# Attention steps taken in pairs on TensorE, with the filler matmuls split into halves of 64 array columns

## What was changed

`by_columns` does a matmul as two halves of 64 columns of the array, that is 64 output partitions each. The projection chunks within the attention, the gate matmul and the output projection within the attention use it; transposes and the expert layer's matmuls stay whole. The loop over steps goes by two: scores i, the key sums of steps i-3 and i-2, the fillers of i and i+1, and then scores i+1, so that they stand right ahead of scores i+2. Scores i still wait for sigmoid i-2, in two separate waits.

```diff
@@ -625,6 +625,13 @@
                                  xs[:, 128 * j:128 * (j + 1)], ident[:])
             mm.then_inc(done, 1)
 
+
+        def by_columns(ps, lhsT, rhs, start, stop):
+            for h in range(2):
+                mm = t.matmul(ps[64 * h:64 * h + 64, :], lhsT[:, 64 * h:64 * h + 64], rhs,
+                              start=start, stop=stop)
+            return mm
+
         def ffn_h_mm(k, ps, dc):
             xs = half(xaT, k)
             return t.matmul(ps, xs[:, 128 * dc:128 * (dc + 1)],
@@ -876,10 +883,10 @@
                     t.wait_ge(pr.sq, n - 3)
             c = CHUNKS[n][1] + (2 if kind == "B" else 0)
             for dc in part:
-                mm = t.matmul(chunk_ps(n),
-                              W_[:, 1024 * dc + 128 * hp:1024 * dc + 128 * (hp + 1)],
-                              fmA[:, T * dc + 512 * c:T * dc + 512 * (c + 1)],
-                              start=(dc == 0), stop=(dc == DC - 1))
+                mm = (t.matmul if n < PRE else by_columns)(
+                    chunk_ps(n), W_[:, 1024 * dc + 128 * hp:1024 * dc + 128 * (hp + 1)],
+                    fmA[:, T * dc + 512 * c:T * dc + 512 * (c + 1)],
+                    start=(dc == 0), stop=(dc == DC - 1))
             if part[-1] == DC - 1:
                 mm.then_inc(pr.pj, 1)
 
@@ -1030,36 +1037,30 @@
                 t.wait_ge(ffD.we, min(b - 16, KIN))
             if b > 16 + KIN:
                 t.wait_ge(ffD.oe, 2 * KIN)
-            t.matmul(pP2[:, 512:1024], gq2rep[:], act2[:, q0:q0 + 512],
-                     start=True, stop=True).then_inc(at.gm, 1)
+            by_columns(pP2[:, 512:1024], gq2rep, act2[:, q0:q0 + 512],
+                       start=True, stop=True).then_inc(at.gm, 1)
 
         def wo_mm(f, j, ps):
             tc, nn = f // 2, f % 2
             if j < HP:
-                return t.matmul(ps, colT[:, T * j + 128 * tc:T * j + 128 * (tc + 1)],
-                                Wb1[:, 1024 * j + 512 * nn:1024 * j + 512 * (nn + 1)],
-                                start=(j == 0), stop=False)
-            return t.matmul(ps, ones_row[0:1, 0:128], brow[0:1, 512 * nn:512 * (nn + 1)],
-                            start=False, stop=True)
+                return (by_columns if tc < KIN else t.matmul)(
+                    ps, colT[:, T * j + 128 * tc:T * j + 128 * (tc + 1)],
+                    Wb1[:, 1024 * j + 512 * nn:1024 * j + 512 * (nn + 1)],
+                    start=(j == 0), stop=False)
+            return (by_columns if tc < KIN else t.matmul)(
+                ps, ones_row[0:1, 0:128], brow[0:1, 512 * nn:512 * (nn + 1)],
+                start=False, stop=True)
 
         t.wait_ge(ffB.oe, TC)
         t.wait_ge(pr.sq, PRE)
-        for i in range(32 * TC + 2):
-            if i >= 2:
-                t.wait_ge(at.sg, i - 1)
-            if i < 32 * TC:
-                scores(i)
-            if i >= 2 and (i - 2) % (2 * TC) == 0 and i < 2 * TC * HP:
-                t.wait_ge(pr.vs, i // (2 * TC) + 1)
-            if i >= 2:
-                key_sums(i - 2)
+        def fill(i):
             b, sc = i // TC, i % TC
-            if sc == 11 and b < 32:
+            if sc == 11:
                 gate_q(b)
             if b <= 16:
                 kq_step(i)
-            if b < 16 or b == 32:
-                continue
+            if b < 16:
+                return
             w, k = b - 16, b - 17
 
             if w < KIN and sc in (3, 8):
@@ -1104,6 +1105,25 @@
                     ffn_o_mm(k, pP2[:, 512:1024], 1).then_inc(ffD.om, 1)
 
 
+
+        for i in range(0, 32 * TC + 4, 2):
+            if i >= 2:
+                t.wait_ge(at.sg, min(i - 1, 32 * TC))
+            if i < 32 * TC:
+                scores(i)
+            for e in (i - 3, i - 2):
+                if 0 <= e < 32 * TC:
+                    if e % (2 * TC) == 0 and e < 2 * TC * HP:
+                        t.wait_ge(pr.vs, e // (2 * TC) + 1)
+                    key_sums(e)
+            if i < 32 * TC:
+                fill(i)
+                fill(i + 1)
+                if i >= 2:
+                    t.wait_ge(at.sg, i)
+                scores(i + 1)
+
+
         def wo_tile(w):
             for f in (2 * w, 2 * w + 1):
                 if w >= KIN + 2:
```

## The program it belongs to

```python
q = _l2norm(split_heads(x_norm @ Wq))
k = _l2norm(split_heads(x_norm @ Wk))
v = split_heads(x @ Wv)
align = jnp.einsum('bhtd,bhsd->bhts', q, k)
resonance = jax.nn.sigmoid((align - THRESH) * SHARP)
gate_q = jnp.einsum('bhtd,d->bht', q, gq)
gate_k = jnp.einsum('bhsd,d->bhs', k, gk)
modulation = resonance * gate_q[..., :, None] * gate_k[..., None, :]
collapse = jnp.einsum('bhts,bhsd->bhtd', modulation, v)
collapse = collapse.transpose(0, 2, 1, 3).reshape(B, T, D)
return collapse @ Wo + bo
```

## Baseline

| what | value |
|---|---|
| median of 3 runs | 1073.87 us (1071.93 to 1074.4) |
| the profiled execution: its time, its span on the slowest core | 1072.47 us, 1070.8 us |
| busy over the span: PE, ACT, DVE, POOL | 87%, 64%, 38%, 32% |
| sigmoids (L1550) | 512, mean 1036 ns, 42.8 us and 42.5 us idle before those of pA and of pB |
| steps begun from 500 to 750 us, and from 750 to 1000 us | 220 and 228 |
| one block in the output stage, first scores to first scores (802.42 to 820.85 us) | 18.43 us |
| granted clock of TensorE from 460 to 1000 us | 1.00 |

### Profiler output for the unedited kernel

How to read it: one execution, slowest core, us unless ns; L and a number is a source line. 1 busy time by engine, 2 the same in 40 slices (tenths; PEclk the granted TensorE clock), 3 DMA queues, 4 the chain that set the end, 5 groups by cost and what they waited for, 6 DMA issues and landing times.

```text
span 1070.8 us, 17578 instructions; the slowest of 8 cores (1064.6 to 1070.8 us)
## 1 busy us (share of the span) xinstructions
PE 932.3 (87%) x5622; PEld 361.5 (34%) x5622; DVE 402.7 (38%) x763; ACT 681.8 (64%) x736; POOL 337.7 (32%) x407
## 2 busy tenths in 40 slices
PE   4489959578888878799999999999999999998885
PEld 2254534234444434223232322222233333332222
DVE  5733010255555540333333333332343444433125
ACT  4630012134545445588888888889888888889952
POOL 3334000245456543665446645442000000000000
PEclk9999979879999999899999999999999999999997
DMA  7798038003544430330221044131112121111011
GB/s 216 169 165 42 1 84 182 20 24 107 151 135 118 123 122 14 78 82 22 60 61 41 26 92 103 41 97 45 40 40 80 41 79 40 74 46 40 1 60 79
DMA packets 35405, 81.38 MB, mean 76 GB/s; under 512 B 13555, under 2 KB 14067, under 8 KB 34294
## 3 DMA queue, kind: packets, MB, share of 16 engines
q1 hardware_dynamic: 19142, 68.70, 21.7%
q0 software_dynamic: 16176, 11.57, 8.3%
HBM read 73.72 MB, written 17.57 MB: 85 GB/s over the span
## 4 chain that ended last, share of the span: by engine, by line
PE 61%; ACT 12%; issue 7%; DVE 6%; POOL 5%; DMA 4%; DVEq 4%; SPq 0%; ACTq 0%; POOLq 0%
PE pP L1015 11%; ACT xt L1550 10%; PE pP L879 9%; PE pA L1002 6%; PE pB L1002 5%; PE pP L1039 5%; PE pA L829 3%; PE pP L764 3%; DVEq L1161 2%; PE pB L845 2%; DMA xt<-x 2%; POOL Wb L457 2%; PE pP L624 1%; DVE st L1159 1%; PE pA L813 1%
## 5 line engine op out<-in xcount | busy, mean ns | idle before, releaser
L1550 ACT ACTIVATE xt<-pA 128x1024 bf16<-128x1024 f32 x256 | 265.2, 1036 | 42.8 <-PE pA L1002 40.2
L1550 ACT ACTIVATE xt<-pB 128x1024 bf16<-128x1024 f32 x256 | 265.3, 1036 | 42.5 <-PE pB L1002 40.1
L1015 PE MATMUL pP<-xt,act 128*64 128x512 bf16 x1024 | 208.3, 404 | 0.7 <-ACT xt L1550 0.7
L879 PE MATMUL pP<-fmA,Wb 128*128 128x512 bf16 x384 | 117.3, 387 | 2.3 <-DVE act L1311 2.3
L1002 PE MATMUL pA<-act,act 64*128 64x512 bf16 x512 | 100.4, 386 | 16.4 <-ACT xt L1550 10.2
L1002 PE MATMUL pB<-act,act 64*128 64x512 bf16 x512 | 100.4, 387 | 8.1 <-ACT xt L1550 7.0
L468 POOL TENSOR_TENSOR rr<-rr,mhalf 128x16 f32<-128x16 f32 (+1 forms) x24 | 91.4, 3810 | 21.0 <-DVE rr L1284 20.3
L1015 PEld LDWEIGHTS pP<-xt,act 128*64 128x64 bf16 x1024 | 56.1, 106 | 117.1 <-issue 117.1
L344 POOL TENSOR_SCALAR veps<-mvD 128x1 f32<-128x1 f32 x16 | 3.5, 218 | 291.7 <-DVE mvD L1162 291.7
L492 POOL TENSOR_TENSOR handle<-act 128x512 bf16<-128x512 bf16 x48 | 49.9, 1039 | 141.1 <-DVE act L1311 97.9
L1311 DVE TENSOR_SCALAR act<-pP,qkb 128x512 bf16<-128x512 f32 x48 | 35.9, 748 | 96.7 <-PE pP L879 95.8
(11 more groups left out here) (189 smaller groups left out, 1200.7 us busy)
## 6 DMA issues: line engine op xcount, KB each, us to landing
xt<-x SPq DMA_DIRECT2D x32, 512.0 KB, 6.5
xb<-xt SPq DMA_DIRECT2D x16, 512.0 KB, 7.4
xt<-rn SPq DMA_DIRECT2D x16, 512.0 KB, 6.2
xt<-rn SPq DMA_DIRECT2D x32, 256.0 KB, 3.9
xt<-xb SPq DMA_DIRECT2D x16, 512.0 KB, 3.6
y<-xt SPq DMA_DIRECT2D x16, 512.0 KB, 2.8
act<-bWk SPq DMA_DIRECT2D x8, 512.0 KB, 5.0
act<-bWq SPq DMA_DIRECT2D x8, 512.0 KB, 5.4
```

The costliest lines, as they stand in the source:

```text
L879: mm = t.matmul(chunk_ps(n), W_[:, 1024 * dc + 128 * hp:1024 * dc + 128 * (hp + 1)], fmA[:, T * dc + 512 * c:T * dc + 512 * (c + 1)], star ...
L1015: mm = t.matmul(pP1[64 * a:64 * a + 64, 512 * (b % 2):512 * (b % 2) + 512], act1[:, 1024 * sc + 128 * hp + 64 * a: 1024 * sc + 128 * hp + ...
L1550: s.activation(RB[:, 1024 * (i % 4):1024 * (i % 4) + 1024], psab(i)[:], AF.Sigmoid, bias=-THRESH * SHARP, scale=SHARP).then_inc(at.sg, 1)
```

## Forecast, written ahead of the run

The loop of PE and ACT through two score buffers was taken to set each pair's time, 2.19 or 1.98 us; 15 us off the projection stage and 8 off the output stage made 23 less: 1050 us, range 1024 to 1073.

## Timing with the edit

New time over old: 1.0074, so slower.

The change made the kernel slightly slower: 1081.07 us median (1079.93 to 1083.84) against 1074.13, a ratio of 1.0074 with a 95% interval of 1.0053 to 1.0095. The profiled execution has a span of 1079.7 us on its slowest core.

What follows compares the result with a forecast made beforehand.

Steps and rivals of the forecast that it cites:

- Each change of array shape costs about 0.11 us, and halves run side by side: PE in attention steps: two 64-column halves take 0.34 us against 0.54 for two whole matmuls; a shape change some 0.11 us.
- PE alone would need 1.96 us for two full steps: PE in attention steps: two shape changes instead of six per two steps, so 2.40 - 4 x 0.11 = about 1.96 us.
- Closing the loop through the two sigmoids gives 1.76 + F/2 a pair: Two-buffer loop of PE and ACT: about 1.76 + F/2 per pair, 2.19 us for four filler matmuls, 1.98 for two.
- way to the other side: Fillers: weight loads of halves not hidden, cycle back at 2.40 us, VectorE waits delay second scores: 1080 us; slower had 0.12.
- Projection stage 15 us less, output stage 8 us less: Stage sums: some 15 us over 272 projection steps, 8 us over 12 output blocks (about 17.8 against 18.43 us each).
- Ten steps of the projection stage take 11.4 us before the change: Projection stage: 250 us for 220 steps gives 11.4 us per ten before, about 10.8 after with the small jobs.

## Review

### Why the prediction was wrong

Forecast was 1050 us, 24 faster, and the kernel came out at 1081, 7 slower. **The main cause: with two score buffers, the scores of a pair's second step stand behind the fillers of both steps, so everything in those fillers, matmuls and waits for VectorE alike, delays the sigmoid that ACT needs next.** ACT's idle time ahead of the second sigmoids of the pairs rose from 42.5 to 104.5 us, while that ahead of the first ones fell from 42.8 to 0.8: 20 us more in all. Moving the second scores between the two fillers, and nothing else, made the changed kernel 18.9 us faster. Two more moves keep VectorE's work off PE's path: the gate matmul goes behind the other fillers of its step, and on VectorE the gated sums of a block go behind that step's projection work. With all three the kernel was 25.2 us faster than the changed one, at 1055.9 us.

- *Each change of array shape costs about 0.11 us, and halves run side by side.* Right. The halves alone, in the old order of steps, brought a step with two filler matmuls from 1.20 to 1.09 us and the kernel to 1053.1 us. The page "TensorEngine Tiling (Array Packing)" of the Trainium skill says, under Key Properties, that changing the tiling mode drains TensorE; the trace agrees, with 0.11 us between stretches of different shape and next to none between key sums and halves.
- *PE alone would need 1.96 us for two full steps.* Right: 1.95 us in the trace. Only every other full pair took that.
- *Closing the loop through the two sigmoids gives 1.76 + F/2 a pair, F being the time of its filler: 2.19 us for four filler matmuls, 1.98 for two.* For full pairs it was right: they took 1.97 and 2.40 us in turn, 2.19 on average. But that is no gain over the halves alone, where two steps take 2 x 1.09 us. As a sum over the stages this step failed, in two ways. First, F was taken as matmul time only. The prediction knew that waits for VectorE inside the fillers would hold up the second scores, but it put them into its way to the other side and not into the sum. They rose from 3.3 to 17.8 us. In the output stage, a pair with the expert layer's small transpose and the gate matmul in one stretch of fillers took 3.39 us, since VectorE must empty the PSUM region that the two share. The two moves that eased such waits brought 13.4 us in pairs, and nothing (1053.1 and 1053.4 us) without pairs.
- Second, the formula is a mean over like pairs, and unlike pairs don't average. Pairs with two filler matmuls were put at 1.98 us; 26 of them with no wait in their filler took 2.25 on average, 17 of these 2.40, as long as the longer full pair. With the waits eased the paired kernel still took 1067.7 us, 18 over the forecast. A late second sigmoid makes the next pair long, however short its filler: after ACT had idled 1.46 us, scores of pA began at 819.97, their sigmoid could start only at 821.21 behind the late one, and the scores that reuse the buffer came at 822.38, 2.41 us later, with one matmul of filler in that pair. A short pair on the other hand can't go far under the 1.84 us that ACT takes for two sigmoids (0.92 each). Losses pass on, and slack isn't stored in two buffers.
- *Projection stage 15 us less, output stage 8 us less.* In the mean of the eight cores they got 1.7 and 6.2 us longer (on the slowest core of each trace 5.8 and 6.2). With the waits eased the projection stage was 6.9 us shorter than before and the output stage 1.4 longer.
- *Ten steps of the projection stage take 11.4 us before the change.* This was misread: from 500 to 750 us 216 steps begin and not 220 (from 750 to 1000 us 223 and not 228), and 272 steps took 319.5 us, which is 11.7 us for ten. The slip made the forecast gain smaller. After the change ten steps took 11.5 us in the median, and not 10.8.
- *The way to the other side: weight loads of the halves not hidden, and waits for VectorE: 1080 us.* The time was nearly met, but by the second half alone. Eight halves took 0.96 us, 4 x 0.21 plus one change of shape: the loads are hidden. With whole fillers in pairs the kernel was slower yet, 1088.1 us.
- Over the halves alone the pairs were to save two more changes of shape in two steps, 0.22 us of PE. That could not be collected, because on average over two pairs the loop through ACT and not PE sets the time. It also fits that the halves are worth 20 us step by step and only 7 us in pairs.

### What to carry to other kernels

When two engines hand a double buffer to and fro, ask what stands between the two fills of the buffers, not how long the busy engine takes in all: here PE saved 44 us of busy time and the kernel lost 7. Fillers that wait for a third engine belong where other work hides that engine's turnaround; putting two of them side by side turns a hidden latency into a wait. When a change has two parts, cost them apart: one part here gains 20 us, and the other on top of it costs 28.

### What the runs showed of the hardware

TensorE's granted clock fell to half after some of the pauses that came with the pairs. Windows of the trace after the change, around a wait of 1.41 us of a filler matmul for VectorE, which ended at 681.40 us (us, PE busy and matmuls, granted clock, DMA share, GB/s):

```profile
676.00:679.00 3.00, 2.71 (x22) 1.00 0.01 1
679.00:681.40 2.40, 0.99 (x14) 1.00 0.00 0
681.40:682.40 1.00, 1.00 (x8) 0.75 0.00 0
682.40:683.40 1.00, 1.00 (x8) 0.50 0.08 16
683.40:684.40 1.00, 1.00 (x8) 0.50 0.00 0
684.40:685.40 1.00, 1.00 (x8) 0.54 0.00 0
685.40:686.40 1.00, 1.00 (x9) 1.00 0.00 0
```

0.50 is the lower of its two levels, 1.2 GHz instead of 2.4. Ahead of it PE had been busy 0.99 us of 2.40. Not every pause does this: in the kernel before, PE stood still from 661.8 to 663.1 us, also waiting for VectorE, and the granted clock stayed at 1.00.

From 460 to 760 us the mean granted clock was 0.98 to 0.99 on the eight cores, against 1.00 before. If all of the missing 1 to 2% of those 300 us were on the path, it would be 3 to 6 us, an estimate. With the waits eased it was 0.99 to 1.00. The clock has no part in the 6.2 us that the output stage lost: from 770 to 990 us it was 1.00 on all eight cores. In the projection stage, how much of what the eased waits brought is clock and how much wait was not separated. The page "TensorE: Matmul & The Clock Gate" of the Trainium skill says in Part 1 that the array falls to half its clock after idling; the trace agrees as to the level, 0.50, here after a pause in the midst of dense work.
